# Mixing factors of a language-model layer: eleven coefficient matrices replaced by one 66-column table read with a stride of zero

### What does this kernel compute?

```python
EMBED_CHOICES = [96, 144, 192]; RATIO_CHOICES = [2, 3, 4]; E_MAX = 192; H_MAX = 768
h_idx = jnp.arange(H_MAX); d_idx = jnp.arange(E_MAX)
for i, e in enumerate(EMBED_CHOICES):
    m_in = (d_idx < e).astype(jnp.float32)
    for j, r in enumerate(RATIO_CHOICES):
        a = alpha_e[i] * alpha_r[j]
        m_out = (h_idx < r * e).astype(jnp.float32)
        C0 = C0 + a * (m_out[:, None] * m_in[None, :])
        c0b = c0b + a * m_out
        C1 = C1 + a * (m_in[:, None] * m_out[None, :])
        c1b = c1b + a * m_in
W0 = w_fc * C0;  b0 = b_fc * c0b;  W1 = w_proj * C1;  b1 = b_proj * c1b
h = layernorm(tok_table[ids] + seg_table[seg] + pos_table)   # with gamma, beta
h = h + attention(layernorm(h))
h = h + new_gelu(layernorm(h) @ W0.T + b0) @ W1.T + b1
```

### What does the change do?

The coefficients are constant over blocks of UNIT = 48 rows or columns, since 48 divides every width. Nine small fp32 products, 16, 5 or 4 columns wide, are written side by side into 66 columns of one PSUM bank in step 0, followed by 12 warming matmuls in place of the four single ones. ScalarE copies the table once, in step 1. VectorE reads each factor 48 times with a stride of zero when it multiplies the weights. The split of the factors into high and low parts goes, with its copies on ScalarE and its subtraction on VectorE; VectorE makes one more small row table.

```diff
-NCOEF = N0 + HC + 1
+NMIX = N0 + HC + 1
+
+UNIT = math.gcd(*EMBEDS, *(r * e for e in EMBEDS for r in RATIOS))
+UH, UD = HID // UNIT, D // UNIT
+TAB1, TABB, TABLE = 2 * UH, 2 * UH + HC * (UD + 1), 2 * UH + HC * (UD + 1) + UD
-WARM_START, WARM_FOLD, WARM_COEF = 26, 4, 1
-COEF_INSIDE = {0: range(0, 4)}
-COEF_STEPS = {0: range(4, 9), 1: range(9, NCOEF)}
+WARM_START, WARM_FOLD, WARM_PROJ = 26, 4, 12
...
@@ scalar
-            act.wait_ge(mixing_in, 16)
-            act.copy(m_out_r[:, :], m_out_sb).then_inc(mix_hi, 1)
-            act.wait_ge(pool_c, 6)
-            act.copy(ones_r[:, :], ones9[:, :]).then_inc(mix_hi, 1)
-            act.wait_ge(mix_done, 3)
-            act.copy(mix_part["hi"][:, :], mix[:, :]).then_inc(mix_hi, 1)
...
             def step(t):
-                for n in (*COEF_STEPS.get(t - 1, ()), *COEF_INSIDE.get(t, ())):
-                    coefficients_out(n)
+                if t == SCORE:
+                    act.wait_ge(table_ps, 1)
+                    act.copy(table[:, :], ps_ow[:, 0:TABLE]).then_inc(table_done, 1)
@@ vector, mix_rows
-                dve.tensor_tensor(mix[:, 0:2], alphas[:, 0:1].to_broadcast([NC9, 2]),
-                                  alphas[:, 1:2].to_broadcast([NC9, 2]), ALU.mult).then_inc(mix_done, 1)
+                dve.tensor_scalar(mix_unit[:, 1:UD + 1], m_in_sb[:, 0:D:UNIT], alphas[:, 0:1], alphas[:, 1:2],
+                                  ALU.mult, ALU.mult).then_inc(mix_done, 1)
+                dve.tensor_tensor(mix_unit[:, 0:1], alphas[:, 0:1], alphas[:, 1:2], ALU.mult).then_inc(mix_done, 1)
@@ vector, mix_weights
+                units = lambda x: x.rearrange("p (u w) -> p u w", w=UNIT)
+                factor = lambda a, n: table[:, a:a + n].unsqueeze(2).to_broadcast([128, n, UNIT])
                 if n < N0:
-                    w = chunk0(n // 2, n % 2)
-                    dve.tensor_tensor(w0[:, w], w0[:, w], coef0[:, w], ALU.mult).then_inc(mixed, 1)
+                    w = units(w0[:, chunk0(n // 2, n % 2)])
+                    dve.tensor_tensor(w, w, factor(n * UH // 2, UH // 2), ALU.mult).then_inc(mixed, 1)
                 elif n < N0 + HC:
                     m = n - N0
-                    w, c = slice(m * D, (m + 1) * D), m * (D + 1)
-                    dve.tensor_tensor(b0[:, m:m + 1], bfc_sb[:, m:m + 1], coef1[:, c:c + 1], ALU.mult)
-                    dve.tensor_tensor(w1[:, w], w1[:, w], coef1[:, c + 1:c + 1 + D], ALU.mult).then_inc(mixed, 1)
+                    w, a = units(w1[:, m * D:(m + 1) * D]), TAB1 + m * (UD + 1)
+                    dve.tensor_tensor(b0[:, m:m + 1], bfc_sb[:, m:m + 1], table[:, a:a + 1], ALU.mult)
+                    dve.tensor_tensor(w, w, factor(a + 1, UD), ALU.mult).then_inc(mixed, 1)
...
-            def mix_low_part():
-                dve.wait_ge(mix_hi, 3)
-                dve.tensor_tensor(mix_part["lo"][:, :], mix[:, :], mix_part["hi"][:, :].bitcast(fp32),
-                                  ALU.subtract).then_inc(mix_lo, 1)
@@ tensor
-            def coefficients(n): ...
+            def factors():
+                pe.wait_ge(mix_done, 4)
+                out = lambda a, n: ps_ow[:, a:a + n]
+                ends = dict(start=True, stop=True, skip_group_check=True)
+                for k in range(2):
+                    pe.matmul(out(k * UH, UH), mix[:, k * 128:(k + 1) * 128], m_out_sb[:, 0:HID:UNIT], **ends)
+                for m in range(HC):
+                    pe.matmul(out(TAB1 + m * (UD + 1), UD + 1), m_out_sb[:, m * 128:(m + 1) * 128], mix_unit[:, :], **ends)
+                pe.matmul(out(TABB, UD), ones9[:, :], mix_unit[:, 1:UD + 1], **ends).then_inc(table_ps, 1)
...
-                for n in COEF_INSIDE.get(t, ()):
-                    coefficients(n)
-                    keep_busy(WARM_COEF)
+                if t == PROJ:
+                    factors()
+                    keep_busy(WARM_PROJ)
...
             def between(t):
-                for n in COEF_STEPS.get(t, ()):
-                    coefficients(n)
                 if t == VALUES - 1:
-                    pe.wait_ge(coef_done, NCOEF)
+                    pe.wait_ge(table_done, 1)
```

More of the change, by code:

```diff
@@ L14 @@
+import math
 import concourse.bass as bass
@@ L55 @@
 N0 = 4
-NCOEF = N0 + HC + 1
+NMIX = N0 + HC + 1
+UNIT = math.gcd(*EMBEDS, *(r * e for e in EMBEDS for r in RATIOS))
+UH, UD = HID // UNIT, D // UNIT
+TAB1, TABB, TABLE = 2 * UH, 2 * UH + HC * (UD + 1), 2 * UH + HC * (UD + 1) + UD
 AHEAD = 4
 WARM = 2 * T
-WARM_START, WARM_FOLD, WARM_COEF = 26, 4, 1
-COEF_INSIDE = {0: range(0, 4)}
-COEF_STEPS = {0: range(4, 9), 1: range(9, NCOEF)}
+WARM_START, WARM_FOLD, WARM_PROJ = 26, 4, 12
 PREFILL = {TOKENS - 1: 0, TOKENS: 1, TOKENS + 2: 2}
-SPLIT_STEPS = {12: range(0, 1), 13: range(1, 3), 14: range(3, 6), 15: range(6, 9), 16: range(9, NCOEF)}
+SPLIT_STEPS = {12: range(0, 1), 13: range(1, 3), 14: range(3, 6), 15: range(6, 9), 16: range(9, NMIX)}
 DRAIN = B + SCORE
@@ L116, in lm_layer @@
         alphas = mixing_sb[:, 2 * D + HID:]
-        MW = 2 + D + 64
+        MW = D + 64
         mix = sb("mix", [NC9, MW])
-        mix_part = {"hi": sb("mix_hi", [NC9, MW], f32r), "lo": sb("mix_lo", [NC9, MW], f32r)}
-        m_out_r = sb("m_out_r", [NC9, HID], f32r)
+        mix_unit = sb("mix_unit", [NC9, UD + 1])
         ones9 = sb("ones9", [NC9, T])
[L122 to L125, removed]
+        table = sb("table", [128, TABLE])
         ident = sb("ident", [128, 128])
@@ L173, in lm_layer @@
         ps_w = [ps_qk, ps_v, *s_bank[0:2]]
-        ps_c = [ps_ow, ps_pv]
         ps_h = [ps_x, ps_qk, ps_v]
@@ L203, in lm_layer @@
         mix_done = sem("mix_done")
[L204 to L207, removed]
+        table_ps = sem("table_ps")
+        table_done = sem("table_done")
         mixed = sem("mixed")
@@ L409, in _ @@
             pipeline(step, between)
-            pool.wait_ge(mixed, NCOEF)
+            pool.wait_ge(mixed, NMIX)
             for g in range(0, NG):
@@ L452, in prefill @@
                          pos_sb[:, :].unsqueeze(1).to_broadcast([T, 4, D])).then_inc(prefilled, 1)
[L454 to L463, removed]
             def exponentials(b, slots):
@@ L591, in mix_rows @@
                 dve.wait_ge(mixing_in, 16)
-                dve.tensor_scalar(mix[:, 2:2 + D], m_in_sb[:, 0:D], alphas[:, 0:1], alphas[:, 1:2],
+                dve.tensor_scalar(mix[:, 0:D], m_in_sb[:, 0:D], alphas[:, 0:1], alphas[:, 1:2],
                                   ALU.mult, ALU.mult).then_inc(mix_done, 1)
-                dve.tensor_scalar(mix[:, 2 + D:MW], m_in_sb[:, 128:D], alphas[:, 0:1], alphas[:, 1:2],
+                dve.tensor_scalar(mix[:, D:MW], m_in_sb[:, 128:D], alphas[:, 0:1], alphas[:, 1:2],
                                   ALU.mult, ALU.mult).then_inc(mix_done, 1)
-                dve.tensor_tensor(mix[:, 0:2], alphas[:, 0:1].to_broadcast([NC9, 2]),
-                                  alphas[:, 1:2].to_broadcast([NC9, 2]), ALU.mult).then_inc(mix_done, 1)
+                dve.tensor_scalar(mix_unit[:, 1:UD + 1], m_in_sb[:, 0:D:UNIT], alphas[:, 0:1], alphas[:, 1:2],
+                                  ALU.mult, ALU.mult).then_inc(mix_done, 1)
+                dve.tensor_tensor(mix_unit[:, 0:1], alphas[:, 0:1], alphas[:, 1:2], ALU.mult).then_inc(mix_done, 1)
             def step(t):
@@ L718, in mix_weights @@
                 dve.wait_ge(ffn_in, 6 * 16)
-                dve.wait_ge(coef_done, n + 1)
+                dve.wait_ge(table_done, 1)
+                units = lambda x: x.rearrange("p (u w) -> p u w", w=UNIT)
+                factor = lambda a, n: table[:, a:a + n].unsqueeze(2).to_broadcast([128, n, UNIT])
                 if n < N0:
-                    w = chunk0(n // 2, n % 2)
-                    dve.tensor_tensor(w0[:, w], w0[:, w], coef0[:, w], ALU.mult).then_inc(mixed, 1)
+                    w = units(w0[:, chunk0(n // 2, n % 2)])
+                    dve.tensor_tensor(w, w, factor(n * UH // 2, UH // 2), ALU.mult).then_inc(mixed, 1)
                 elif n < N0 + HC:
                     m = n - N0
-                    w, c = slice(m * D, (m + 1) * D), m * (D + 1)
-                    dve.tensor_tensor(b0[:, m:m + 1], bfc_sb[:, m:m + 1], coef1[:, c:c + 1], ALU.mult)
-                    dve.tensor_tensor(w1[:, w], w1[:, w], coef1[:, c + 1:c + 1 + D], ALU.mult).then_inc(mixed, 1)
+                    w, a = units(w1[:, m * D:(m + 1) * D]), TAB1 + m * (UD + 1)
+                    dve.tensor_tensor(b0[:, m:m + 1], bfc_sb[:, m:m + 1], table[:, a:a + 1], ALU.mult)
+                    dve.tensor_tensor(w, w, factor(a + 1, UD), ALU.mult).then_inc(mixed, 1)
                 else:
-                    dve.tensor_tensor(b1[:, :], bproj_sb, coef_b[:, :], ALU.mult).then_inc(mixed, 1)
+                    dve.tensor_tensor(units(b1[:, :]), units(bproj_sb), factor(TABB, UD), ALU.mult).then_inc(mixed, 1)
             def split_hidden(g, m):
@@ L753, in between @@
                     mix_rows()
-                if t == TOKENS:
```

(1 more changed line is left out.)

### Where does the old version spend its time?

How to read it: one execution, slowest core, us unless ns; L and a number is a source line. 1 busy time by engine, 2 the same in 40 slices (tenths; PEclk the granted TensorE clock), 3 DMA queues, 4 the chain that set the end, 5 groups by cost and what they waited for, 6 DMA issues and landing times.

```text
span 208.2 us, 4009 instructions
## 1 busy us (share of the span) xinstructions
PE 188.5 (91%) x1301; PEld 135.3 (65%) x1301; DVE 142.2 (68%) x384; ACT 116.4 (56%) x366; POOL 104.4 (50%) x187
## 2 busy tenths in 40 slices
PE   7988967999899999999999898869889999999874
PEld 5745634566566656665666566548568998989774
DVE  3777061578877977797778676854488688587762
ACT  2556255368766966786687579875862322232100
POOL 7668162557777787768743947764232104003300
PEclk9999597699999999999999999999999999999999
DMA  5275101011011101110100000000000002020021
GB/s 159 77 205 134 15 2 19 0 20 24 1 21 19 19 6 19 19 20 2 19 3 0 5 3 0 0 0 3 0 0 3 2 2 76 0 79 0 0 94 57
DMA packets 6502, 5.86 MB, mean 28 GB/s; under 512 B 841, under 2 KB 6105, under 8 KB 6482
## 3 DMA queue, kind: packets, MB, share of 16 engines
q1 hardware_dynamic: 4194, 3.65, 5.9%
q0 software_dynamic: 1920, 1.57, 5.1%
q10 hardware_dynamic: 368, 0.39, 0.7%
HBM read 4.03 MB, written 1.57 MB: 27 GB/s over the span
## 4 chain that ended last, share of the span: by engine, by line
PE 44%; ACT 16%; POOL 15%; DVE 13%; issue 10%; POOLq 0%; DVEq 0%; ACTq 0%
POOL rstd L342 8%; PE ps_qkv L843 7%; PE ps_s L970 6%; PE ps_x L843 4%; PE ps_s L792 4%; ACT x L541 4%; PE ps_qkv L861 3%; POOL ve L340 3%; PE ps_s L972 3%; ACT p L468 3%; DVE oT L646 2%; ACT v_sb L487 2%; PE ps_pv L970 2%; POOL nbias L402 2%; ACT x2T L497 2%
## 5 line engine op out<-in xcount | busy, mean ns | idle before, releaser
L468 ACT ACTIVATE p<-ps_s,nmax 128x128 f32<-128x128 f32 x96 | 33.9, 380 | 0.0
L342 POOL TENSOR_TENSOR rstd<-ve,half_neg 128x1 f32<-128x1 f32 x48 | 28.4, 592 | 3.9 <-POOL ve L340 0.2
L610 DVE SCALAR_TENSOR_TENSOR cos_part<-ps_qkv,rstd,rope_sb 128x384 f32<-128x384 f32 x16 | 9.9, 617 | 25.9 <-PE ps_qkv L865 25.9
L417 POOL TENSOR_TENSOR H<-H,b 128x768 f32<-128x768 f32 x4 | 8.0, 2010 | 37.0 <-PE ps_pv L972 37.0
L329 POOL DMA_INDIRECT H<-in_tok_table,ids_seg_sb x16 | 24.2, 1512 | 4.4 <-issue 2.8
L367 POOL TENSOR_TENSOR qk<-cos_part,sin_part 128x384 f32<-128x384 f32 x16 | 16.0, 999 | 20.3 <-DVE sin_part L612 20.3
L970 PE MATMUL ps_s<-w_parts,hT_hi 128*128 128x384 f32 x72 | 21.9, 357 | 2.2 <-DVE hT_lo L741 1.3
L861 PE MATMUL ps_qkv<-wqkv,x1T 128*128 128x288 f32 x64 | 20.6, 448 | 2.2 <-ACT coef_b L463 1.4
L541 ACT ACTIVATE x<-H,nbias,rstd 128x192 f32<-128x192 f32 x16 | 8.8, 547 | 23.8 <-POOL nbias L402 23.8
L741 DVE TENSOR_TENSOR hT_lo<-h_act,hT_hi 128x512 fp32r<-128x512 f32 x24 | 21.2, 882 | 0.8
L468 ACT ACTIVATION_READ_ACCUMULATOR p<-ps_s,nmax 128x1 f32 x96 | 21.0, 219 | 0.0
(11 more groups left out here) (134 smaller groups left out, 446.4 us busy)
## 6 DMA issues: line engine op xcount, KB each, us to landing
out<-H SPq DMA_DIRECT2D x3, 384.0 KB, 2.6
w<-in_w_proj SPq DMA_DIRECT2D x1, 576.0 KB
rows_sb<-in_rows_in SPq DMA_DIRECT2D x2, 192.0 KB, 4.2
w<-in_w_fc SPq DMA_DIRECT2D x1, 384.0 KB
w<-in_w_fc SPq DMA_DIRECT2D x2, 192.0 KB
out<-H SPq DMA_DIRECT2D x4, 96.0 KB, 1.6
H<-in_tok_table,ids_seg_sb POOLq DMA_INDIRECT x16, 3.6
proj_sb<-in_qkv_low_rank ACTq DMA_DIRECT2D x2, 108.0 KB, 3.3
```

The source lines that it names most:

```text
L342: pool.tensor_tensor(rstd[k][b % 2][:, :], ve[k][:, :], half_neg[:, :], ALU.pow)\
L468: e = act.activation(p[:, h * T:(h + 1) * T], s_bank[h // 2][:, (h % 2) * T:(h % 2 + 1) * T], ACT.Exp, bias=nmax[:, h:h + 1], accum_out=rs ...
```

### How long did it take before?

| what | value |
|---|---|
| time, median of 3 runs | 210.47 us (209.82 to 210.82) |
| the profiled execution | 210.03 us, span 208.2 us |
| PE (TensorE) busy | 188.5 us, 91% of the span |
| DVE (VectorE) busy | 142.2 us, 68% |
| ACT (ScalarE) busy | 116.4 us, 56% |
| POOL (GpSimd) busy | 104.4 us, 50% |

### What was expected?

At the pipeline's head the chain runs through TensorE, with one wait for ScalarE; 210.5 - 2.85 - 2.05 - 0.3 + 0.2 + 0.4 = 205.9, and some chance of a full-clock stretch made it 205.5 us, range 202.8 to 207.6.

### Faster or slower?

New time over old: 0.961, so faster.

The changed kernel takes 201.81 us (median of 4 runs, 200.79 to 203.6), against 210.14 us before (4 runs, 209.66 to 210.82); the ratio is 0.961, with a 95% interval of 0.952 to 0.970. The profiled execution took 200.79 us, with a span of 199.0 us and a mean granted clock of 0.998; before these were 208.2 us and 0.966.

The account below looks back on a forecast made before the run.

Parts of the forecast that it names:

- The products between steps 0 and 1: Behind step 0, five coefficient products between row 1's tokens being ready (20.09 us) and its projection (22.95) go: about 2.85 us.
- copies: A ScalarE conversion ahead of step 0 and copies inside it were to give perhaps 0.3 us more.
- a longer step 0: Nine products and twelve warming matmuls replace about 3 us in step 0, perhaps delaying the next transposes; 0.2 us in the sum.
- The wait ahead of step 2: Behind step 1, TensorE's wait for the last coefficient copy before projecting row 2, 31.94 to 33.99, goes: about 2.05 us.
- The clock: Both slow stretches expected to stay, with more short work inside them, costing about 0.4 us; one gone would give about 2 us.
- The strongest way to a slower kernel: Tiny products leave TensorE so little active that it runs at half clock from step 0 to step 2: 212.2 us; slower 0.04.
- The stride of zero: Multiplications in steps 12 to 16 keep their number of elements, so reading with a stride of zero costs nothing.

### Why was the prediction too cautious?

The prediction said 205.5 us, 5.0 us faster, with a range down to 202.8; measured were 201.8 us, 8.3 us faster. Main cause of the measured outcome: the change took five pairs of coefficient matmuls with the copies of ScalarE ahead of them (3.27 us of lead in the trace) and one wait (2.05 us) from TensorE's path in the first steps, 5.3 us together, and two stretches of 6.7 us at half clock went with them, 4.2 us more. The sum of 9.5 us is reached by the projection of row 3, and 9.2 us of it are still there at the end of the span. Why the clock stayed up is shown only in part.

**The products between steps 0 and 1: right in the sum.** The prediction gave 2.85 us to the products and 0.3 to copies, less 0.2 for a longer step 0, thus 2.95 us. The projection of row 1 started at 23.02 us before and 19.75 after: 3.27 us. It starts now as soon as its tokens are copied. The small terms came out otherwise: nothing was won ahead of step 0 (the projection of row 0 starts at 13.42 us against 13.32), and the transposes of row 1 were not delayed but started 0.36 us sooner, although the nine products and the warming took 3.5 us where the old work took 2.8, because before they had waited 0.77 us for ScalarE, which had a coefficient to copy first.

**The wait ahead of step 2: right.** It was given 2.05 us, from the end of the transposes at 31.94 to 33.99 us. In the changed kernel the projection follows the transposes with no idle. When only this wait was put back into the changed kernel, by copying the table late, it cost 1.7 us of idle and, with the clock that was low for a time in all four of those runs, 3.9 us in all (205.7 us).

**The clock: the step that failed.** The prediction assumed that both half-clock stretches stay and cost 0.4 us more, and it gave no row for why they should stay; one of them gone was a remark worth 2 us. Both were gone in the profiled run. The steps of the pipeline give the size. From the projection of row 1 to that of row 2 it took 10.97 us before (23.02 to 33.99) and 7.34 after (19.75 to 27.09), 3.63 less, of which 2.05 are the wait and 1.6 the clock. From row 2 to row 3 it took 9.69 us before (to 43.68) and 7.08 after (to 34.17), 2.6 less, and before the clock was at half for 6.2 us of that step. With 4.2 us gained in place of 0.4 lost the same sum gives 205.9 - 0.4 - 4.2 = 201.3 us. The median lies 0.5 us above that, as two of the four runs have the mean clock of one such stretch (0.983, 202.8 and 203.6 us, against 200.8 and 200.9 us). How many stretches a run has is in part chance: the changed kernel had none or one with the same code.

**What lowered the clock.** It goes with the coefficient work as a whole: 21 runs of the kernel before had mean clocks of 0.935 to 0.966, and the changed kernel, with or without its warming or with ten narrow products added, 0.981 to 0.999 in 13 runs. Which part of that work does it is less clear. The warming is not what was missing: the changed kernel without any warming matmuls kept a clock of 0.999 in its best run and took 201.2 us; the kernel before with twelve in step 0 in place of four stayed at 0.943 to 0.967 and gained 0.8 us. The ten narrower products by themselves don't do it: put back as dead work they cost 1.3 us of chain, left the clock at 0.999 in three of four runs, and the kernel took 202.4 us. With the four pairs of wide products of step 0 put back (nine rows by 384 columns, no reader), the mean clock was 0.974 to 0.983 in all four runs, in the profiled one it fell at 18.7 us while they ran, and the kernel took 206.2 us. So these products are the best candidate for the first stretch, and not more: without them the clock fell for a time in 7 of 13 runs too, and with them step 0 was also longer. The Trainium skill, "TensorE: Matmul & The Clock Gate", section "A second HAM failure mode: psum-queue depth-cycling", tells of a bf16 kernel whose cycling through PSUM banks leaves TensorE idle in short gaps, and whose clock goes up and down for it. The kernel before also takes two banks in turn, but its trace shows no idle between the products ahead of the first fall, only the one of 0.77 us ahead of the transposes. Gaps of 0.19 us between the products appear where they ran at full clock, in the kernel before with more warming (at 21.9 and 22.8 us, with a fall at 24.6). The clock fell also where the wide products had no copies behind them, so the pattern isn't needed for a fall; whether it adds to one is open.

**What stays open.** The cause of the second stretch is open. With the wait put back the mean clocks were 0.967 to 0.983, but in the profiled run the clock fell 0.8 us ahead of the wait, and when the last two coefficient products of the kernel before were moved forward, so that TensorE no longer waited, a step 2 at half clock was seen all the same (208.8 us, clocks 0.949 to 0.973). That the wait makes a fall likelier is compatible with the runs, and not shown. Whether the wide products lower the clock, and if so by their width, their nine rows, their place in step 0 or the longer step, wasn't tried.

**The strongest way to a slower kernel** was that the tiny products leave TensorE too little active and the clock at half from step 0 to step 2, 212.2 us. It did not occur: behind nine products of 16, 5 or 4 columns the clock stayed at 1.00 in the profiled runs, even without warming, and no run of the changed kernel, with warming or without, took more than 203.6 us.

**The stride of zero: right.** It was priced at nothing, and the multiplications took 532 ns for 384 elements and 351 ns for 192, against 534 and 351 before. The Trainium skill, "VectorE: DVE Perf Modes", section "The TRN2 errata — SBUF-src ops pay a fixed extra latency per instruction", has (N + 151)/0.96 ns for an fp32 addition of two tensors of N elements, a rule by the number of elements alone. Taken over to these multiplications, it gives an estimate of 557 and 357 ns. This trace agrees within 5% for both forms.

### What carries over to other kernels?

Price a stretch at half clock as part of the gain when the change takes away the work that stands at its start: take the rows at the other clock, here 2.29 against 1.14 us for the same projection, and put the whole difference, here 4.2 us, into the range and not only a part of it into the centre. The half clock is in the price of removed work as well: ten narrow products took 2.96 us at half clock and 1.3 at full. And once the cause of an idle is gone, try whether the warming put beside it is still needed: here twelve warming matmuls delayed the next projection by 1.1 us in the traces (6.33 against 5.27 us behind the projection of row 0), and the kernel without them was not slower (201.2 against 201.8 us).

Small factors that are constant over blocks need no full matrices: a read with a stride of zero cost the multiplication nothing, and nine products in 2.1 us replaced 22 and their eleven copies.

### What did the runs show of the hardware?

- The recorded busy share does not order the clock. In the kernel before TensorE was recorded busy in 3.13 of 3.9 us (16.0 to 19.9 us), and then its clock fell; with eight more warming matmuls it was busy in 2.95 of 3.00 us (14.7 to 17.7 us) ahead of a fall; in the changed kernel the clock stayed full through 24 to 28 us with 2.64 busy of 4.00, and behind it.
- Eight more warming matmuls in the kernel before moved the low stretches (from 19.9 to 26.6 and 33.5 to 40.2 us, to 17.7 to 21.2, 24.6 to 28.0 and 31.4 to 38.2 us) without shortening their sum of 13.4 to 13.7 us.
- The same code has runs that keep the clock and runs that lose it for a time: the mean clock of the changed kernel without warming was 0.999, 0.991, 0.991, 0.982 and 0.981, its time 199.5 to 202.1 us. An estimate from the means, (1 - 0.991) x 200 / 0.5 and (1 - 0.982) x 200 / 0.5, gives 3.6 and 7.2 us at half clock; the traces have stretches of 3.4 to 3.5 us and of 6.7 to 6.8 us.
